# Two layers of cross-attention: the feed-forward as a stage of its own, and the last tile's second layer beside the feed-forward of the tile before it

### What does this kernel compute?

```python
# x (4, 2048, 512); ctx_1024 (4, 154, 512); the mask is all ones
# layer 0: 16 heads of 32, rmsnorm of query, context and output
q_norm = rmsnorm(query, g_q);  c_norm = rmsnorm(context, g_c)
Q, K, V = heads(q_norm @ Wq), heads(c_norm @ Wk), heads(c_norm @ Wv)
attn = softmax(Q K^T * hd ** -0.5)
out = (attn V) @ Wo
x = rmsnorm(query + out, g_out)
# layer 1: 8 heads of 16, without norms, and a feed-forward
Qh, Kh, Vh = heads(x @ W_q), heads(ctx @ W_k), heads(ctx @ W_v)
attn_out = (softmax(Qh Kh^T / 4) Vh) @ W_o
X = x + attn_out
h = relu(X @ w1.T + b1)
return h @ w2.T + b2 + X
```

### What was edited?

The steps of the feed-forward get counters of their own (`PE_C`, `ACT_C`, `DVE_C`), and `step` takes a fourth tile `c_` for it. In the steps before the last two, `c_` is `b_` and the order stays. In the step of tile 14's layer 1 the feed-forward is left out; behind it a hand-written order puts tile 14's feed-forward between the units of tile 15's layer 1. For that, tile 14's feed-forward uses the banks of stage `f`, and tile 15 keeps its state in `xt_in` and `AT` instead of `XT` and `XS`. The fillers of the last tile go. At the head, the wait of the stacks of tile 0 moves from `vvr` (the last matmul of the prelude) to `vr`, the wait for `vvr` stands before `store_values1`, and the filler block of tile 0 goes from 34 to 16 matmuls.

```diff
 PE_B = Steps(["ss", "rb", "q"] + nums("m{}", 16) + ["mt"]
              + [n for g in range(G1) for n in [f"r{g}"] + nums(f"s{g}" + "{}", 4) + [f"v{g}"]]
-             + nums("xo{}", C) + nums("h{}", C) + nums("f{}", C))
+             + nums("xo{}", C))
+PE_C = Steps(nums("h{}", C) + nums("f{}", C))
 ACT_B = Steps(nums("x2h{}", C) + ["qh", "negm"] + [n for g in range(G1) for n in [f"er{g}"] + nums(f"e{g}" + "{}", 4)]
-              + ["oh"] + nums("xh{}", C) + nums("h{}", C))
+              + ["oh"] + nums("xh{}", C))
+ACT_C = Steps(nums("h{}", C))
 DVE_B = Steps("ms x2_0 x2_1 x2l0 x2_2 x2l1 x2_3 x2l2 x2l3".split() + ["ql"] + nums("mx{}", 16) + ["od0", "rc0", "on0", "od1", "rc1", "on1", "ot", "ol"]
-              + ["xo0", "xo1", "xl0", "xo2", "xl1", "xo3", "xl2", "xl3"]
-              + [n for f in range(C) for n in (f"hh{f}", f"hl{f}")] + nums("f{}", C))
+              + ["xo0", "xo1", "xl0", "xo2", "xl1", "xo3", "xl2", "xl3"])
+DVE_C = Steps([n for f in range(C) for n in (f"hh{f}", f"hl{f}")] + nums("f{}", C))
 POOL_B = Steps(["ry"] + nums("xb{}", C))
 
 
...
+RING_C = in_turn(PE_C.names, (0, 1))
+RING_LAST = [(u, b) for u, b in RING_B if u not in PE_C.names]
...
+        def x_of(t):
+            return xt_in if static_last(t) else XT
+
+        def split_of(t):
+            return AT if static_last(t) else XS
+
+        def out_bank(t, unit):
+            return ring_f[bank_c(unit)] if static_second_last(t) else ring_b[bank_b(unit)]
 
...
             sp.wait_ge(stacks_out, 16 * 4)
             load_keys0(0)
-            sp.wait_ge(pre_pe, PRE_PE.upto(0, "vvr"))
+            sp.wait_ge(pre_pe, PRE_PE.upto(0, "vr"))
             for n in range(3):
                 stack0(0, n)
             stack_max0(0)
             sp.wait_ge(values_out, 16 * (B + 1))
             load_values0(0)
+            sp.wait_ge(pre_pe, PRE_PE.upto(0, "vvr"))
             store_values1()
             store_keys1()
             sp.wait_ge(values1_out, 16 * (B + 1))
...
-            step(NT - 1, NT - 2, NT - 3)
-            step(None, NT - 1, NT - 2)
-            step(None, None, NT - 1)
+            step(NT - 1, NT - 2, NT - 3, NT - 3)
+            step(None, NT - 1, NT - 2, None)
+            b_, c_ = NT - 1, NT - 2
+            for n in range(3):
+                stack1(b_, n)
+            stack_max1(b_)
+            for n in range(4):
+                store(c_, n)
+            for n in range(4):
+                store(b_, n)
...
             def add_b2(b_, m):
 
                 pool.wait_ge(dve_b, DVE_B.upto(b_, f"xl{m}"))
-                pool.tensor_tensor(XT[:, m, :], XT[:, m, :], b2_c[:, m:m + 1].to_broadcast([P, T]), ALU.add).then_inc(pool_b, 1)
-
-            def step(f, a, b_):
+                pool.tensor_tensor(x_of(b_)[:, m, :], x_of(b_)[:, m, :], b2_c[:, m:m + 1].to_broadcast([P, T]), ALU.add).then_inc(pool_b, 1)
+
...
             def hidden(b_, f):
-                act.wait_ge(pe_b, PE_B.upto(b_, f"h{f}"))
+                act.wait_ge(pe_c, PE_C.upto(b_, f"h{f}"))
                 if f >= 2:
-                    act.wait_ge(dve_b, DVE_B.upto(b_, f"hl{f - 2}"))
-                act.activation(Ht[:, f % 2, :], ring_b[bank_b(f"h{f}")][:, :], ACT.Relu, bias=b1_c[:, f:f + 1],
-                               scale=1.0 / WS).then_inc(act_b, 1)
-
-            def step(f, a, b_):
+                    act.wait_ge(dve_c, DVE_C.upto(b_, f"hl{f - 2}"))
+                act.activation(Ht[:, f % 2, :], out_bank(b_, f"h{f}")[:, :], ACT.Relu, bias=b1_c[:, f:f + 1],
...
-            step(None, None, NT - 1)
+                step(i + 2, i + 1, i, i)
+            step(None, NT - 1, NT - 2, None)
+            b_, c_ = NT - 1, NT - 2
+            hidden(c_, 0)
+            hidden(c_, 1)
+            for m in range(C):
+                x2_hi(b_, m)
+            hidden(c_, 2)
+            q1_hi(b_)
+            hidden(c_, 3)
+            neg_max1(b_)
+            for g in range(G1):
+                exps1(b_, g, 4)
+                for j in range(4):
+                    exps1(b_, g, j)
+            o1_hi(b_)
+            for m in range(C):
+                x_split(b_, m)
+            for n in range(C):
+                hidden(b_, n)
...
-                step(i + 2, i + 1, i)
-            step(None, NT - 1, NT - 2)
-            step(None, None, NT - 1)
+                step(i + 2, i + 1, i, i)
+            step(None, NT - 1, NT - 2, None)
+            b_, c_ = NT - 1, NT - 2
+            mean_y(b_)
+            hidden(c_, 0)
+            x2_norm(b_, 0)
+            x2_norm(b_, 1)
+            x2_lo(b_, 0)
+            x2_norm(b_, 2)
+            x2_lo(b_, 1)
+            x2_norm(b_, 3)
+            x2_lo(b_, 2)
+            x2_lo(b_, 3)
+            hidden(c_, 1)
+            q1_lo(b_)
+            for n in range(4):
+                maxima1(b_, n)
+            hidden(c_, 2)
+            for n in range(4, 10):
+                maxima1(b_, n)
+            hidden(c_, 3)
+            for n in range(10, 16):
+                maxima1(b_, n)
+            residual_out(c_, 0)
+            residual_out(c_, 1)
+            o1_turn(b_, 0)
+            o1_norm(b_, 0)
+            residual_out(c_, 2)
+            o1_turn(b_, 1)
+            o1_norm(b_, 1)
+            o1_back(b_)
+            o1_lo(b_)
+            residual_out(c_, 3)
+            residual_x(b_, 0)
+            residual_x(b_, 1)
+            x_split(b_, 0)
+            residual_x(b_, 2)
+            x_split(b_, 1)
+            residual_x(b_, 3)
+            x_split(b_, 2)
+            x_split(b_, 3)
+            for n in range(C):
+                hidden(b_, n)
+            for n in range(C):
+                residual_out(b_, n)
 
 
...
             def free_b(b_, unit):
-                wait_bank(RING_B, READER_B, {"act": act_b, "dve": dve_b}, {"act": ACT_B, "dve": DVE_B}, b_, unit)
+                ring = RING_LAST if static_last(b_) else RING_B
+                wait_bank(ring, READER_B, {"act": act_b, "dve": dve_b, "act_c": act_c, "dve_c": dve_c},
+                          {"act": ACT_B, "dve": DVE_B, "act_c": ACT_C, "dve_c": DVE_C}, b_, unit)
                 return ring_b[bank_b(unit)]
+
+            def free_c(c_, unit):
+                if static_second_last(c_):
+                    if unit in ("h0", "h1"):
+                        pe.wait_ge(dve_f, DVE_F.upto(NT - 1, "mx31"))
+                        pe.wait_ge(act_f, ACT_F.upto(NT - 1, "negm"))
+                    else:
+                        wait_bank(RING_C, READER_B, {"act_c": act_c, "dve_c": dve_c}, {"act_c": ACT_C, "dve_c": DVE_C}, c_, unit)
+                else:
+                    wait_bank(RING_B, READER_B, {"act": act_b, "dve": dve_b, "act_c": act_c, "dve_c": dve_c},
+                              {"act": ACT_B, "dve": DVE_B, "act_c": ACT_C, "dve_c": DVE_C}, c_, unit)
+                return out_bank(c_, unit)
 
             def x_spread(f):
...
-                    keep_busy(bank, (34, 26)[a])
+                    keep_busy(bank, (16, 26)[a])
...
-                keep_busy(bank, 12 if static_last(b_) else 6 if static_second_last(b_) else 1)
+                keep_busy(bank, 0 if static_last(b_) else 6 if static_second_last(b_) else 1)
...
-                if static_last(b_):
-                    keep_busy(bank, 6)
...
-                if k == 0 and static_last(b_):
-                    keep_busy(bank, 6)
                 pe.wait_ge(dve_b, DVE_B.upto(b_, f"x2l{k}"))
-                ins = split_chunk(bank[:, :], lambda p, c: WQ1[:, p, c, :], lambda q, c: XS[:, q, c, :], k, C)
+                ins = split_chunk(bank[:, :], lambda p, c: WQ1[:, p, c, :], lambda q, c: split_of(b_)[:, q, c, :], k, C)
                 if k == C - 1:
...
-                if static_last(b_) or static_second_last(b_) and n < 10:
-                    keep_busy(bank, 5 if n == 0 else 1)
+                if static_second_last(b_) and n < 10:
+                    keep_busy(bank, 1)
...
                 if static_last(b_):
-                    keep_busy(free_b(b_, f"s{g}{j}" if j < 4 else f"r{g}"), 12 if g == 0 and j == 4 else 1)
+                    free_b(b_, f"s{g}{j}" if j < 4 else f"r{g}")
...
             def hidden(b_, f, k):
-                bank = free_b(b_, f"h{f}") if k == 0 else ring_b[bank_b(f"h{f}")]
+                bank = free_c(b_, f"h{f}") if k == 0 else out_bank(b_, f"h{f}")
                 if f == 0:
                     pe.wait_ge(dve_b, DVE_B.upto(b_, f"xl{k}"))
                 ins = split_chunk(bank[:, :], lambda p, c: W1[:, p, c, f * P:(f + 1) * P],
-                             lambda q, c: XS[:, q, c, :], k, C)
+                             lambda q, c: split_of(b_)[:, q, c, :], k, C)
                 if k == C - 1:
-                    ins.then_inc(pe_b, 1)
+                    ins.then_inc(pe_c, 1)
 
             def ffn_out(b_, m, k):
-                bank = free_b(b_, f"f{m}") if k == 0 else ring_b[bank_b(f"f{m}")]
+                bank = free_c(b_, f"f{m}") if k == 0 else out_bank(b_, f"f{m}")
                 if m == 0:
```

(171 more changed lines are left out.)

18 lines of the change are left out of this document (10 added, 8 removed).

### What does the profiler show before the change?

One profiled execution on the slowest core, in us unless ns is written; L12 is line 12 of the kernel. 1 busy time (PEld: TensorE's weight loads), 2 busy tenths in 40 slices (PEclk: granted clock), 3 DMA queues, 4 the chain that ended last, 5 costly groups with the idle time before them and its releaser, 6 DMA issues.

```text
span 1469.2 us, 25767 instructions
## 1 busy us (share of the span) xinstructions
PE 1409.2 (96%) x8042; PEld 567.1 (39%) x8042; DVE 1012.2 (69%) x1901; ACT 635.4 (43%) x1185; POOL 355.7 (24%) x315
## 2 busy tenths in 40 slices
PE   4898999999999999999999999999999999999988
PEld 3343344343434334343434434343434434342423
DVE  6737786858677686858667685858768685865544
ACT  5532635444353535444353545435253545424321
POOL 7211214132212314121221414122121413220211
PEclk9899999999999999999999999999999999999999
DMA  9664321413332320413232230323242130121000
GB/s 326 118 188 120 98 44 65 105 34 109 80 100 56 122 47 35 118 49 109 58 121 56 94 74 29 105 67 109 50 130 56 65 104 29 40 69 43 15 26 29
DMA packets 95106, 120.96 MB, mean 82 GB/s; under 512 B 18656, under 2 KB 56032, under 8 KB 95072
## 3 DMA queue, kind: packets, MB, share of 16 engines
q1 hardware_dynamic: 93200, 118.81, 28.6%
q10 hardware_dynamic: 1872, 1.72, 0.4%
HBM read 66.41 MB, written 22.22 MB: 60 GB/s over the span
## 4 chain that ended last, share of the span: by engine, by line
PE 80%; DVE 11%; ACT 5%; issue 3%; DMA 1%; SPq 0%; POOL 0%; ACTq 0%; DVEq 0%
PE pair L1457 49%; PE pair L1559 4%; PE pair L1599 3%; PE pair L1603 3%; PE pair L1615 3%; PE pair L1470 3%; PE pair L1585 3%; DVE XH L1139 3%; PE pair L1664 2%; DVE XT L1134 2%; ACT Pr L849 2%; DVE ybuf L1118 2%; PE pair L1683 1%; PE pair L1699 1%; PE pair L1703 1%
## 5 line engine op out<-in xcount | busy, mean ns | idle before, releaser
L1457 PE MATMUL pair<-XH,W 128*128 128x512 f16 x1536 | 356.0, 379 | 1.6 <-DVE XH L1189 1.1
L1088 DVE TENSOR_REDUCE mx<-pair 128x2 f32<-128x308 f32 x512 | 227.9, 468 | 63.7 <-PE pair L1559 61.6
L1457 PEld LDWEIGHTS pair<-XH,W 128*128 128x128 f16 x1536 | 149.9, 98 | 169.3 <-DVE XH L1189 2.3
L1457 PE MATMUL pair<-AO,WO 128*128 128x512 f16 x768 | 198.0, 379 | 1.0 <-POOL AO L677 0.9
L1457 PE MATMUL pair<-AT,WQ 128*128 128x512 f16 x768 | 191.6, 379 | 0.5 <-DVE mx L1088 0.5
L677 POOL TENSOR_TENSOR AO<-ybuf,AO 128x512 f16<-128x512 f32 x64 | 83.3, 1312 | 447.1 <-ACT AO L819 447.1
L805 ACT ACTIVATE Pr<-pair 128x512 f32<-128x512 f32 x256 | 139.9, 593 | 72.4 <-PE pair L1585 70.3
L684 POOL TENSOR_TENSOR xres<-xres 128x512 f32<-128x512 f32 x48 | 61.4, 1279 | 425.0 <-ACT xres L823 424.9
L1152 DVE TENSOR_REDUCE mx<-pair 128x2 f32<-128x308 f32 x256 | 113.0, 474 | 44.3 <-PE pair L1664 43.0
L1559 PE MATMUL pair<-img,Qs 128*128 128x308 f16 x512 | 134.2, 297 | 7.7 <-DVE Qs L1082 3.4
L849 ACT ACTIVATE Pr<-pair 128x512 f32<-128x512 f32 x160 | 88.3, 593 | 60.4 <-PE pair L1688 52.8
(11 more groups left out here) (177 smaller groups left out, 1955.4 us busy)
## 6 DMA issues: line engine op xcount, KB each, us to landing
Qst<-Qs SPq DMA_DIRECT2D x192, 128.0 KB, 2.5
xin<-x SPq DMA_DIRECT2D x16, 1024.0 KB, 5.5
xt_in<-xt SPq DMA_DIRECT2D x16, 1024.0 KB, 7.0
xres<-xt SPq DMA_DIRECT2D x16, 1024.0 KB, 8.9
out<-outb SPq DMA_DIRECT2D x64, 256.0 KB, 2.0
Q1st<-Q1s SPq DMA_DIRECT2D x192, 32.0 KB, 5.6
img<-stacks_d SPq DMA_DIRECT2D x12, 154.0 KB, 3.3
values_d<-Pr ACTq DMA_DIRECT2D x1, 1344.0 KB, 5.0
```

Of the source, the lines that this page charges most:

```text
L1088: dve.tensor_reduce(mx[:, s, 4 * m + 2 * half:4 * m + 2 * half + 2], ring_f[bank_f(f"m{n}")][:, 0:UNIT].rearrange("p (h k) -> p h k", h=2) ...
L1457: ins = pe.matmul(dst, lhs(p, c), rhs(q, c), start=c == 0 and n == 0, stop=c == chunks - 1 and n == len(PASSES) - 1)
```

### What were the times without the change?

| | |
|---|---|
| time, median of 3 | 1472.39 us (1470.73 to 1473.55) |
| profiled execution, its own time | 1470.89 us |
| its span | 1469.2 us |
| busy: PE, DVE, ACT, POOL | 96%, 69%, 43%, 24% |
| chain that ended last: PE, DVE, ACT, issue | 80%, 11%, 5%, 3% |
| mean granted clock of TensorE | 0.995 |

### What was predicted before the run?

TensorE was taken to bound the kernel, except in the last tile, a chain of waits over all engines. Tail about minus 9.5 and head minus 3.6 summed to minus 13.1: 1459.3 us, range 1455 to 1464.

### Did it help?

The edit hardly moved the run time (-0.47%).

| | before | changed |
|---|---|---|
| time, median | 1472.39 us | 1464.66 us (1463.86 to 1466.20) |
| profiled execution, its own time | 1470.89 us | 1464.66 us |
| its span | 1469.2 us | 1462.9 us |
| mean granted clock of TensorE | 0.995 | 0.988 |

The ratio is 0.9953, 95% interval 0.9942 to 0.9965: faster by 7.7 us, or 0.5%, and 0.7 us above the upper end of the predicted range.

What follows compares the result with a forecast made beforehand.

Steps and rivals of the forecast that it cites:

- minus 9.5 at the tail: Last tiles: feed-forward moved into the last tile's waits, less what comes back, was to save about 9.5 us.
- minus 3.6 at the head: Ahead of tile 0's first scores: stack loads starting 4.0 us earlier and a shorter filler block save 3.6 us.
- the 7.81 us of the twelve stack loads: Head: the twelve stack loads take 7.81 us from 82.80 before the change; they were to start 4.0 us earlier.
- The sums of the last tile: Last tile: sum of squares estimated ready at 1384.4 us, not 1378, behind GpSimd's three additions and four bias additions.
- The gap foreseen as one of 4 us: Start of the last tile: TensorE was to idle some 4 us.
- 2.3 for longer maxima: Last tile: VectorE's share of the moved work was to lengthen the maxima by about 2.3 us.
- 0.6 for the second query: Last tile: ScalarE's order was to delay the second query by 0.6 us.
- 3 for the clock: Last tile: two stretches with gaps, one on a thinner chain, each at 1.4 us lost, cost about 3 us.
- 1 for a shorter norm phase: Last tile: a shorter norm phase was to save about 1 us.
- The foreseen gap ahead of the last output projection: Last tile: TensorE was to idle 3 us ahead of the output projection, taken to be without fillers.
- The 5.4: Tail: 5.4 us set against the 20.8 saved, with the sum of squares ready at 1384.4 us.
- The way to slower: Last tile and last feed-forward: without fillers the clock stays at half, costing another 20.8 us, about 1480; slower 0.03.

### Why was the prediction wrong?

**The main cause.** The change takes 10.96 us off the tail and adds 4.66 us at the head, in the profiled executions; the time falls by 7.7 us. The prediction had 1459.3 us: minus 9.5 at the tail, minus 3.6 at the head. The step that failed is the head, in its sign: the filler block ahead of the first scores was cut by the 3.9 us by which the stack loads start earlier, as if the loads ended that much earlier too, and nothing was set down for the clock there. What the head did instead: TensorE stood idle for 2.35 us behind the 16 fillers, was then granted half its clock for some 13.5 us, and lost 5.6 us in that stretch. With the wait and the filler block of the head put back and the tail left changed the kernel took 1461.26 us. With only the filler block put back to 34 it took 1461.43 us, with the block at 27 it took 1458.86 us, and with 16 fillers and the loads back at their old place 1466.59 us. So the short filler block loses it, whether the loads are early or late.

**How the fillers lose it.** The loads start 3.9 us earlier (78.90 instead of 82.80 us), and 18 fillers of 0.217 us went, 3.9 us. But the scores that wait for the loads came only 1.6 us earlier (91.43 instead of 93.04); the other 2.35 us are the gap. TensorE was granted half its clock from 94 us to about 107 us, and at the second group of values, at 112.46 instead of 108.50 us, the kernel was 4.0 us late: a stretch that took 15.5 us before took 21.0, so 5.6 us were lost in it. The last 0.7 us of the 4.66 go by 140 us, where the granted clock was 0.83 in 10 us. Whether the change causes that is open: with the head put back the clock was 0.90 and 0.93 in the 20 us from 120 us, and with 34 fillers and early loads it was 1.00. The Trainium skill says in TensorE: Matmul & The Clock Gate, section "What's actually happening", that "the default state is throttled, and activity releases the throttle"; the trace agrees: the granted clock fell to 0.50 behind the gap and the first scores (TensorE busy 0.57 and 1.22 us in two windows of 2 us) and came back to 1.00 behind windows that were full of matmuls.

**Why the loads were not as early as their start.** The prediction took the 7.81 us of the twelve stack loads as a constant and moved it. In the new place they took 9.56 us to issue, and from issue to landing a median of 3.3 us instead of 2.5. The earlier place does it: behind 34 fillers, with nothing else changed, issuing them took 9.79 us in the early place and 7.79 in the late one. The DMA engines were over 90% busy from 78 to 81 us already before the change, and nearly idle (0.03) from 83 to 84 us, where the stacks used to start. ScalarE's four stores of the rest of the values, which now fall beside the stacks, took 2.94 us to issue instead of 1.86, and 4.1 us to land instead of 2.1. That these stores and the stacks slow each other is a reading of the traces; neither was taken away to try it. The Trainium skill says in DMA: Bandwidth & Descriptors, section "Issuing engines are not separate DMA queues", that DMAs started by different engines run on the same 16 DMA engines and interleave; both streams growing longer where they overlap agrees with it.

**The tail, up to the sums of squares.** The mechanism held: 96 matmuls of feed-forward, 20.8 us, leave the front, and the additions on GpSimd, formerly hidden behind them, appear. The sums of the last tile were put at 1384.4 us and started at 1385.26, counted without the 4.66 us of the head: 15.8 us earlier than before, where the time put down makes 16.7. One part of the path was missed: the last quarter of tile 15's output projection waits 2.13 us for a bank that VectorE reads only after its splits for tile 14; before, feed-forward matmuls stood in front of it. The gap foreseen as one of 4 us was two, of 2.1 and 2.5 us.

**The tail, behind the sums.** Foreseen were 4.9 us given back: 2.3 for longer maxima, 0.6 for the second query and 3 for the clock, less 1 for a shorter norm phase. Measured are 4.9 us, which is luck, as the parts differ. The norm phase did not get shorter: from the sums to the end of the second query it took 12.57 us instead of 9.23, 3.3 more, with matmuls of the moved feed-forward between its steps. With fillers in both gaps that stretch took 11.35 us, so 1.2 of the 3.3 are the clock and 2.1 are not. The maxima took 9.75 us instead of 8.33, 1.4 us more and not 2.3. The clock cost 2.35 us in all by the traces, about half of it ahead of the sums; by the medians, 1462.27 us with the gaps filled, it was 2.4. The foreseen gap ahead of the last output projection did not come: its 14 fillers are still in the kernel (3.02 us in the chain, at 1430.13), and the clock was 1.00 there. That was a misreading of the diff.

**The sum itself.** The terms written down for the tail (20.8 less 5.4, and 1 more, less 2.3, 0.6 and 3) add up to minus 10.5, and not to the 9.5 beside them. The 5.4 does not follow from its own times either: 1401.06 less 20.8 is 1380.3, and 1384.4 is 4.1 later, which would make minus 11.8. That each of these lies near the measured 10.96 is in part luck, as its parts are off by more. The terms as written with the same head would have given minus 14.1, further off than the 13.1 of the forecast.

**The way to slower.** The half clock through the whole last tile did not come: with the moved matmuls in between, the granted clock was 1.00 in each 10 us from 1400 to 1460 us.

### What carries over to other kernels?

A block of fillers is sized by where the awaited thing lands, not by how much earlier its transfer starts: when a transfer is moved, leave the block long, read the landing in the new trace, and trim then. Sixteen fillers instead of the 27 that reach to the landing (2.4 us too few) cost this kernel 5.6 us by the second group of values and 5.1 to 5.8 us in the time (in the profiled executions 5.6, of which 4.6 by the first store and 1.0 in the tail, through the clock there). Thirty-four, seven too many, cost 1.5 us at the same place; in the time that is not clear of noise. When independent work is moved from ahead of a chain into it, look at what that work hid before it went (here a bank wait on VectorE and additions on GpSimd, and a half clock behind each gap), and count the moved work itself where it stands between the steps of the chain (here 2.1 us ahead of the second query).

When two variants of one end of a kernel are compared by a few microseconds, check in the traces that the difference lies at that end. Between the kernels with 27 and 34 fillers 2.4 of 2.6 us lay in the other one, where the code is the same and only the granted clock differed.

### What did the runs show of the hardware?

In the changed kernel, gaps of TensorE of 2.1 and 2.5 us at the tail and of 2.35 us at the head were each followed by half clock: about 3.4 us of it behind each of the two at the tail, which had dense matmuls behind them, and some 13.5 us for the one at the head, which had few until 98 us. There the clock fell about 2 us after the gap had ended, when the matmuls had already begun again. The same sparse scores behind a filler block without a gap kept 1.00 with 34 fillers, with 27, with the head put back and in the kernel before.

The same gap does not always end the same way. The wait of 2.13 us at the tail, in kernels that differ only in the head, was followed by half clock in three profiled executions (12 matmuls in 4.46 us) and by a clock of 1.00 in two (2.76 us).
